# A spare square root ahead of the squares, another order of products in a period, and the second norm ahead of the fifth key job's copy

## The chip, the cores and the metric

The kernel runs on one core of one Trainium2 chip. The metric is device time in microseconds (us), the median of several executions. TensorE multiplies matrices, VectorE and ScalarE copy products out of the accumulators (PSUM banks) and do the arithmetic of norms and softmax, GpSimd scales the softmax rows, and SyncE issues the transfers.

## The reference

One layer on 16 sequences of 64 tokens (1024 tokens of 512 numbers, fp32), with a residual sum after each of three parts:

```
x = x + cross_attention(layernorm(x), ctx)       # 16 heads of 32, causal softmax
x = x + latent_attention(layernorm(x))           # 20 heads: a = h @ [q_a; kv_a].T,
                                                 # rms_norm of its first 192 and next 128 columns,
                                                 # rotary on the last 64, causal softmax, o_w
x = x + moe(layernorm(x))                        # 64 experts, 6 of them per token, and a shared FFN
```

The rms_norm divides by the square root of a mean of squares: `x * rsqrt(mean(x*x) + eps) * w`.

## The kernel before

The tokens are cut into eight tiles of 128 (t = 0 to 7). The attention part is one hand-written list, `STEPS`, which every engine walks in the same order, each doing its own share of a step. `first_steps` brings tile 0 through the cross attention; then `period(t)` runs eight times and does the latent attention of tile t beside the cross attention of tile t+1 and the first jobs of tile t+2. `last_steps` does the shared FFN and the routing, and behind it a loop runs over the experts, two by two, with weights that arrive in four buffers.

A "job" is a group of products into one of five PSUM banks, taken in rotation by the job's number (`JB = 5`). TensorE waits until the bank's last content was copied (`wait_copied`); the copying engine waits until the bank is filled (`wait_filled`). The names that matter here:

- `a`: the joint projection of a tile, 128x384. ScalarE squares its two parts with a running sum (lines 578 and 579) and takes two square roots (581, 582); VectorE does the rotary part (748 to 752) as soon as the sums are there, then waits for the roots, takes reciprocals (754) and scales the bank into `an` (755 to 757). The last of these frees the bank. `aT` turns `an` over (line 930).
- `K0` to `K4`: the keys of four heads each, in two banks (x is copied by ScalarE, y by VectorE): products of full 128x128 shape (line 1023), then of 64x128 (line 1028).
- `S b0`, `S b1`, `S b2`: scores of eight, eight and four heads (1072: 128x64 shape, 1076: 64x64), with mask, maximum and difference on VectorE (679, 682, 683) and exp on ScalarE (543). `R b0` and so on: sum and reciprocal on VectorE (687, 688), the multiplication on GpSimd (464). `Tb0` and so on: turning the rows over (line 951). `Ab0` and so on: rows times values (line 1047, 64x64). `S a0` to `Aa1` are the same of the cross attention (scores: line 1063, 128x64).
- `v2_0` to `v2_2` (line 939) and `v` (903): values, 128x64 shape. `xT`, `x2T`, `x3T` (line 910): normed rows turned over. `q` (916), `k` (898), `o` (921), `o2` (945, ten products of 512 columns): full shape.
- `stat` and `norm` of ln1, ln2, ln3: VectorE takes mean and variance (653, 654), ScalarE the root (537), VectorE the reciprocal and the normed rows (657, 664).

ScalarE's exp and its square root live in different tables; the build puts a table load ahead of an instruction that lacks its own.

Of the kernel before, what the change touches and what calls it, by code (L numbers as in the profile page):

```python
# [62 lines left out]
def pairs_of(name):  # L63

    n = int(name[1])
    return range(4 * n, min(4 * n + 4, XH // 2 if name[0] == "a" else MH // 2))


def job(t, *names):
    return [("job", n, t) for n in names]  # L70


def both(t, *names):
    return [("job", n + half, t) for n in names for half in "xy"]


def score(t, name):
    return [("S", name, t)]


def rest(t, name):
    return [("R", name, t)]


def norm(t, name, *between):
    return [("stat", name, t), *between, ("norm", name, t)]
# [11 lines left out]
def period(t):  # L98

    nxt, pre = t + 1 < NT, t + 2 < NT  # L100
    o = score(t + 1, "a0") if nxt else []
    if t:
        o += [("norm", "ln3", t - 1)]
    o += both(t, "K0")
    if nxt:
        o += rest(t + 1, "a0") + score(t + 1, "a1")
    o += both(t, "K1")
    if t:
        o += job(t - 1, "x3T")
    if nxt:  # L110
        o += rest(t + 1, "a1") + job(t + 1, "Ta0")
    o += job(t, "v2_0") + score(t, "b0") + both(t, "K2")
    if nxt:
        o += job(t + 1, "Ta1")
    o += rest(t, "b0") + both(t, "K3")
    if pre:
        o += [("stat", "ln1", t + 2)]
    if nxt:
        o += both(t + 1, "Aa0", "Aa1")
    o += job(t, "v2_1") + score(t, "b1")  # L120
    if pre:
        o += [("norm", "ln1", t + 2)]
    if nxt:
        o += job(t + 1, "o") + [("stat", "ln2", t + 1)]
    o += job(t, "Tb0")
    if nxt:
        o += [("norm", "ln2", t + 1)]
    o += both(t, "K4") + rest(t, "b1") + job(t, "v2_2")
    if nxt:
        o += job(t + 1, "x2T")  # L130
    o += score(t, "b2") + both(t, "Ab0") + job(t, "Tb1") + rest(t, "b2")
    if nxt:
        o += job(t + 1, "a")
    else:
        o += job(t, "gl0")
    o += both(t, "Ab1")
    if pre:
        o += job(t + 2, "xT", "k") + job(t, "Tb2") + job(t + 2, "q") + job(t + 1, "aT") + both(t, "Ab2") + job(t + 2, "v")
    elif nxt:
        o += job(t, "g00", "Tb2", "g01") + job(t + 1, "aT") + both(t, "Ab2") + job(t, "g02")  # L140
    else:
        o += job(t, "u00", "Tb2", "gt0") + [("exps", 0, t)] + job(t, "u01") + both(t, "Ab2") + job(t, "u02") + [("top", 0, t)]
    o += job(t, "o2") + [("stat", "ln3", t)]
    if not nxt:
        o += [("norm", "ln3", t)] + job(t, "d0", "d1", "x3T", "d2", "d3")
    return o
# [28 lines left out]
def build(nc, x, ctxT, consts, wqT, wkvT, woutT, waT, lnw, mw, qrT, wvbT, woT,  # L175
# [5 lines left out]
    with hold:  # L181
# [13 lines left out]
        small = sb("small", [P, 64])  # L195
# [79 lines left out]
        std = {n: small[:, 12 + k:13 + k] for k, n in enumerate(LN)}  # L275
        rstd = {n: small[:, 15 + k:16 + k] for k, n in enumerate(LN)}
        ss, rms, rrms = (small[:, 18 + 2 * k:20 + 2 * k] for k in range(3))
        lnw_all = small[:, 24:28]
        mx8, sum8, rsum8 = small[:, 32:40], small[:, 40:48], small[:, 48:56]
        mx, den, rden = (sb(n, [P, 3, 8]) for n in ("mx", "den", "rden"))  # L280

# [36 lines left out]
        def bank_of(name, t):  # L318
            return job_bank[NTH["job"][name, t] % JB]

        def wait_filled(eng, name, t):
            n = NTH["job"][name, t]
            eng.wait_ge(filled[n % JB][0], n // JB + 1)
# [198 lines left out]
        def _(act):  # L522
# [6 lines left out]
            def step(kind, name, t):  # L529
                def to(dst, src=None):  # L530

                    wait_filled(act, name, t)
                    copies(nc.scalar.copy(dst, bank_of(name, t)[:, :] if src is None else src), name, t)  # L533

                if kind == "stat":
                    act.wait_ge(ln_var[name][0], t + 1)
                    nc.scalar.activation(std[name], mv[name][:, 1:2], ACT.Sqrt, bias=eps5).then_inc(ln_std[name][0], 1)
                elif kind == "S":
                    n, w = NTH["S"][name, t], 2 * SQ * len(pairs_of(name))
                    wait_unit(act, masked_ready, name, t)  # L540
                    if n >= 3:
                        wait_filled(act, "T" + UNITS[n - 3][0], UNITS[n - 3][1])
                    nc.scalar.activation(probs[:, n % 3, 0:w], masked[:, n % 2, 0:w], ACT.Exp, scale=scale_of[name[0]]).then_inc(exp_done[0], 1)  # L543
                elif kind == "job":
                    if name[0] == "A" and name[3] == "x":
                        m, bank = pairs_of(name[1:3]), bank_of(name, t)
                        if name[1] == "a":
                            of = slice(m.start // 2, m.stop // 2)
                            to(cT[0:P // 2, of], bank[0:P // 2, 0:2 * P].rearrange("p (a b) -> p a b", b=P))
                        else:  # L550
                            to(c2T[0:DV, m.start:m.stop], bank[0:DV, 0:len(m) * P].rearrange("p (a b) -> p a b", b=P))
                    elif name[0] == "M" and name[2] == "x":
                        m, heads = int(name[1]), bank_of(name, t)[:, 0:2 * QR].rearrange("p (a b) -> p a b", b=QR)
                        of = slice(2 * m, 2 * m + 2)
                        wait_filled(act, name, t)
                        nc.scalar.copy(MT[:, of, 0:P], heads[:, :, 0:P])
                        copies(nc.scalar.copy(MT[:, of, 2 * P:2 * P + QR - P], heads[:, :, P:QR]), name, t)
                    elif name[0] == "K" and name[2] == "x":
                        to(kk[:, 2 * int(name[1])], bank_of(name, t)[:, 0:2 * QR])
                    elif name == "k":  # L560
                        to(flat(kT))
                    elif name == "q":
                        to(flat(qT))
                    elif name == "v":
                        to(v)
                    elif name == "xT":
                        to(flat(xnT))
                    elif name == "x2T":
                        to(flat(x2T))
                    elif name == "x3T":  # L570
                        to(x3nT[:, :, tokens(t)], bank_of(name, t)[:, :].rearrange("p (k t) -> p k t", t=P))
                    elif name[0:2] == "v2":
                        m = pairs_of("b" + name[3])
                        to(v2[:, m.start * P:m.stop * P], bank_of(name, t)[:, 0:len(m) * P])
                    elif name == "a":
                        bank = bank_of(name, t)
                        wait_filled(act, name, t)
                        nc.scalar.activation(junk[:, 0:QR], bank[:, 0:QR], ACT.Square, accum_out=ss[:, 0:1])
                        nc.scalar.activation(junk[:, QR:QR + KL], bank[:, QR:QR + KL], ACT.Square, accum_out=ss[:, 1:2]).then_inc(rms_sum[0], 1)
                        act.wait_ge(rms_sum[0], t + 1)  # L580
                        nc.scalar.activation(rms[:, 0:1], ss[:, 0:1], ACT.Sqrt, bias=eps6, scale=1.0 / QR)
                        nc.scalar.activation(rms[:, 1:2], ss[:, 1:2], ACT.Sqrt, bias=eps6, scale=1.0 / KL).then_inc(rms_std[0], 1)
                    elif name[0:2] == "gl":
                        to(lgT[0:E], bank_of(name, t)[0:E, :])
                    elif name[0] == "g" and name[1] != "t":
                        wait_filled(act, name, t)
                        hid = (hid_first, hid_second)[int(name[1])]
                        copies(nc.scalar.activation(hid[:, int(name[2])], bank_of(name, t)[:, :], ACT.Silu), name, t)

                elif kind == "exps":  # L590
                    of = slice(name * NT // 2, (name + 1) * NT // 2)
                    wait_copied(act, (f"gt{name}", t))
                    nc.scalar.activation(ex[:, of], lg[:, of], ACT.Exp).then_inc(lg_exp[0], 1)
# [282 lines left out]
        def _(pe):  # L876
# [10 lines left out]
            def one_bank(name, t):  # L887
                bank = bank_of(name, t)

                def ready(*names):  # L890

                    wait_copied(pe, *((m, t) for m in names), NTH["job"][name, t] - JB)
# [47 lines left out]
                                      start=True, stop=True)  # L940
                elif name == "o2":
                    loads("wo")
                    ready(*(f"A{u}{half}" for u in B_UNITS for half in "xy"))
                    for k in range(MH // 2):
                        last = mm(bank[:, :], c2T[:, k], WoT[:, k], start=k == 0, stop=k == MH // 2 - 1)  # L945
                elif name[0] == "T":
                    n, w = NTH["S"][name[1:], t], len(pairs_of(name[1:]))
# [276 lines left out]
```

## Time and profile before

| | us |
|---|---|
| median of three runs | 846.76 (846.68 to 847.88) |
| the profiled execution, its own time | 847.99 |
| its span in the trace | 846.2 |
| mean granted share of TensorE's clock | 0.992 |

The attention takes the span up to about 456 us, the shared FFN and the routing up to about 518 us, the experts the rest. A row of a timeline gives start, duration, engine, line and, in brackets, how long the engine stood idle before it and who ended that. Matmul rows overlap: the end of one is later than the start of the next, so the distance from start to start tells what a job takes. The number behind x counts matmul passes, two to an fp32 product.

### The profile page before, as it was taken

Reading aid. Unit: us, or ns where it says so; the run is one execution under the profiler, and the core shown is the slowest. Engines: PE = TensorE matmul, PEld = TensorE weight load, DVE = VectorE, ACT = ScalarE, POOL = GpSimd, SP = SyncE. Lnnn points to the kernel's source line nnn. Section 1 sums busy time; section 2 is a strip of 40 time slices with the busy share of each in tenths; the row PEclk is TensorE's granted clock in tenths of the full one; section 3 lists DMA queues with packets and bytes.
Section 4 is the critical chain, followed back from the end, with each engine's and each line's share of the span. In section 5 each row is a group of like instructions: output and inputs, shape, how many; then the busy total and the mean of one; then the engine's idle time right before and its main releaser. Section 6 shows DMA issues by size and latency. Waiting matters only on the chain.

```text
span 846.2 us, 15738 instructions
## 1 busy us (share of the span) xinstructions
PE 796.5 (94%) x6176; PEld 559.2 (66%) x6176; DVE 388.8 (46%) x875; ACT 248.4 (29%) x462; POOL 256.3 (30%) x221
## 2 busy tenths in 40 slices
PE   5899999999999999999999999999999999999981
PEld 4667667666767757675654466787788777777750
DVE  1557374673737657374346852342333323323324
ACT  2335344261534525234221301222222212212200
POOL 2201112112121201110001423565655555555430
PEclk9999999999999999999999999999999999999996
DMA  9741000000000000030000706999999999999848
GB/s 341 273 170 57 1 14 2 14 2 13 2 2 13 2 13 2 1 100 33 13 1 13 273 1 233 371 322 331 325 328 340 335 325 318 334 326 335 272 102 280
DMA packets 46918, 131.86 MB, mean 156 GB/s; under 512 B 8690, under 2 KB 10226, under 8 KB 46864
## 3 DMA queue, kind: packets, MB, share of 16 engines
q1 hardware_dynamic: 32672, 106.16, 33.8%
q0 software_dynamic: 14192, 24.94, 13.0%
q8 instruction: 39, 0.64, 0.3%
q14 instruction: 15, 0.12, 0.0%
HBM read 114.53 MB, written 24.90 MB: 165 GB/s over the span
## 4 chain that ended last, share of the span: by engine, by line
PE 78%; DMA 14%; DVE 3%; ACT 2%; issue 2%; SPq 1%; POOL 0%; DVEq 0%; POOLq 0%; ACTq 0%
PE s_all L1118 13%; DMA arena<-experts_w 10%; PE job_bank L945 8%; PE job_bank L1023 7%; PE job_bank L980 5%; PE job_bank L1131 5%; PE job_bank L1028 4%; PE job_bank L921 3%; PE job_bank L916 3%; PE job_bank L1047 3%; PE job_bank L1134 3%; PE job_bank L926 2%; PE job_bank L988 2%; PE s_all L1072 2%; PE job_bank L939 2%; PE job_bank L951 2%
## 5 line engine op out<-in xcount | busy, mean ns | idle before, releaser
L1118 PE MATMUL s_all<-arena 128*128 128x128 f32 x1536 | 182.9, 276 | 4.3 <-ACT arena L603 2.8
L1118 PEld LDWEIGHTS s_all<-arena 128*128 128x128 f32 x1536 | 176.5, 192 | 7.3 <-issue 5.0
L502 POOL DMA_INDIRECT sums<-arena x63 | 99.9, 1585 | 122.2 <-DVE arena L834 81.5
L464 POOL TENSOR_TENSOR arena<-arena,rden 128x512 f32<-128x512 f32 (+1 forms) x40 | 38.2, 956 | 324.3 <-DVE rden L688 324.3
L533 ACT COPY arena<-job_bank 128x512 f32<-128x512 f32 (+3 forms) x146 | 71.0, 503 | 87.9 <-PE job_bank L916 28.2
L493 POOL DMA_INDIRECT arena<-x3n_rows,arena x64 | 67.2, 1049 | 41.3 <-issue 35.7
L642 DVE COPY arena<-job_bank 128x384 f32<-128x384 f32 (+4 forms) x120 | 67.8, 570 | 18.7 <-PE job_bank L1028 10.0
L603 ACT COPY arena<-job_bank 128x512 f32<-128x512 f32 x64 | 37.4, 586 | 122.0 <-PE job_bank L1104 121.8
L613 ACT ACTIVATE arena<-s_all 64x384 f32<-64x384 f32 x64 | 31.0, 484 | 143.7 <-PE s_all L1118 143.7
L945 PE MATMUL job_bank<-arena 128*128 128x512 f32 x160 | 70.6, 596 | 0.0
L834 DVE TENSOR_SCALAR arena<-job_bank,arena 128x512 f32<-128x512 f32 x64 | 45.1, 746 | 55.2 <-PE job_bank L1134 31.2
L1023 PEld LDWEIGHTS job_bank<-arena 128*128 128x128 f32 x480 | 56.7, 191 | 9.2 <-issue 8.9
L1023 PE MATMUL job_bank<-arena 128*128 128x128 f32 x480 | 62.6, 280 | 0.0
L1131 PE MATMUL job_bank<-arena 128*128 128x512 f32 x128 | 60.3, 593 | 1.4 <-issue 1.4
L945 PEld LDWEIGHTS job_bank<-arena 128*128 128x128 f32 x160 | 29.9, 190 | 37.7 <-issue 37.3
L821 DVE TENSOR_TENSOR arena<-arena,s_all 64x256 f32<-64x256 f32 x32 | 13.5, 423 | 85.6 <-ACT arena L613 85.6
L743 DVE TENSOR_TENSOR x_all<-x_all,job_bank 128x512 f32<-128x512 f32 x16 | 11.0, 687 | 76.5 <-PE job_bank L945 67.2
L543 ACT ACTIVATE arena<-arena 128x512 f32<-128x512 f32 (+1 forms) x40 | 23.5, 588 | 75.5 <-DVE arena L683 75.5
L1104 PEld LDWEIGHTS job_bank<-cst,arena 128*128 128x128 f32 x256 | 28.3, 141 | 25.8 <-issue 24.6
L472 POOL TENSOR_TENSOR arena<-arena,cst 128x512 f32<-128x512 f32 x32 | 32.3, 1041 | 37.1 <-ACT arena L533 37.1
L980 PE MATMUL job_bank<-x3nT,arena 128*128 128x512 f32 x96 | 43.6, 600 | 0.0
L1104 PE MATMUL job_bank<-cst,arena 128*128 128x128 f32 x256 | 40.2, 280 | 1.7 <-DVE x_all L740 1.1
(126 smaller groups left out, 1049.5 us busy)
## 6 DMA issues: line engine op xcount, KB each, us to landing
arena<-experts_w SPq DMA_DIRECT2D x64, 640.0 KB, 10.6
arena<-experts_w SPq DMA_DIRECT2D x64, 512.0 KB, 7.5
arena<-mw SPq DMA_DIRECT2D x5, 960.0 KB, 15.8
arena<-woT SPq DMA_DIRECT2D x1, 2560.0 KB, 11.2
sums<-arena SPq DMA_DIRECT2D x8, 256.0 KB, 10.4
x3n_rows<-arena SPq DMA_DIRECT2D x8, 256.0 KB, 2.0
sums<-x_all SPq DMA_DIRECT2D x2, 1024.0 KB, 9.2
arena<-sums SPq DMA_DIRECT2D x2, 1024.0 KB, 7.0
```

The source lines that it names most:

```text
L464: nc.gpsimd.tensor_tensor(p, p, rden[:, n % 3, 0:heads].unsqueeze(2).to_broadcast([P, heads, SQ]), ALU.mult).then_inc(norm_done[0], 1)
L493: nc.gpsimd.indirect_dma_start(gx[:, e % G], None, x3n_rows, bass.IndirectOffsetOnAxis(row_of[:, e:e + 1], 0), bounds_check=TOK - 1, oob_i ...
L502: nc.gpsimd.indirect_dma_start(sums[e % 2], bass.IndirectOffsetOnAxis(row_of[:, e:e + 1], 0), eo[:, e % G], None, bounds_check=TOK - 1, oo ...
L533: copies(nc.scalar.copy(dst, bank_of(name, t)[:, :] if src is None else src), name, t)
L642: copies(nc.vector.tensor_copy(dst, bank_of(name, t)[:, :] if src is None else src), name, t)
L834: nc.vector.tensor_scalar(eo[:, r % G], eo_bank[r % 2][:, :], w, None, ALU.mult).then_inc(eo_ready[0], 1)
L945: last = mm(bank[:, :], c2T[:, k], WoT[:, k], start=k == 0, stop=k == MH // 2 - 1)
L980: last = mm(bank[:, :], w[:, k, m * P:(m + 1) * P], x3nT[:, k, h * 512:(h + 1) * 512], start=k == 0, stop=k == KD - 1)
L1023: mm(bank[par][:, of], MT[:, m + par, of], klT, start=c == 0, stop=False)
L1104: last = nc.tensor.transpose(turn_bank[r % 2][:, k * P:(k + 1) * P], gx[:, r % G, k * P:(k + 1) * P], ident)
L1118: last = mm(gu_bank[r % 2][:, m * P:(m + 1) * P], w[:, k, m], gxT[:, r % 2, k * P:(k + 1) * P], start=k == 0, stop=k == KD - 1)
L1131: mm(eo_bank[par][:, :], hid_e[:, (2 * q + par) % 4, 0:P], w_pair[q][:, of:of + D], start=True, stop=False)
```

## The change

Three things. In `a`, ScalarE takes a square root of a constant, into a spare column, before it waits for the bank. In `period`, `norm ln2` follows `stat ln2` at once, `Tb0` comes behind `K4` and `v2_2` behind `x2T`; at the period's end `aT` comes behind `Ab2`, and `v` behind `o2`. And `o2` waits for the last pairs' copies (`Ab2`) only before its ninth product, since `Ab2` now stands one short job ahead of it.

```
@@ period(t)
     if nxt:
-        o += job(t + 1, "o") + [("stat", "ln2", t + 1)]
-    o += job(t, "Tb0")
-    if nxt:
-        o += [("norm", "ln2", t + 1)]
-    o += both(t, "K4") + rest(t, "b1") + job(t, "v2_2")
+        o += job(t + 1, "o") + norm(t + 1, "ln2")
+    o += both(t, "K4") + job(t, "Tb0") + rest(t, "b1")
     if nxt:
         o += job(t + 1, "x2T")
-    o += score(t, "b2") + both(t, "Ab0") + job(t, "Tb1") + rest(t, "b2")
+    o += job(t, "v2_2") + score(t, "b2") + both(t, "Ab0") + job(t, "Tb1") + rest(t, "b2")
...
     if pre:
-        o += job(t + 2, "xT", "k") + job(t, "Tb2") + job(t + 2, "q") + job(t + 1, "aT") + both(t, "Ab2") + job(t + 2, "v")
+        o += job(t + 2, "xT", "k") + job(t, "Tb2") + job(t + 2, "q") + both(t, "Ab2") + job(t + 1, "aT")
...
     o += job(t, "o2") + [("stat", "ln3", t)]
+    if pre:
+        o += job(t + 2, "v")
@@ scalar, job "a"
                         bank = bank_of(name, t)
+                        nc.scalar.activation(root_ahead, eps6, ACT.Sqrt)
                         wait_filled(act, name, t)
@@ tensor, job "o2"
-                    ready(*(f"A{u}{half}" for u in B_UNITS for half in "xy"))
+                    ready(*(f"A{u}{half}" for u in B_UNITS[0:2] for half in "xy"))
                     for k in range(MH // 2):
+                        if k == pairs_of("b2").start:
+                            wait_copied(pe, *((f"Ab2{half}", t) for half in "xy"))
                         last = mm(bank[:, :], c2T[:, k], WoT[:, k], start=k == 0, stop=k == MH // 2 - 1)
```

In the changed file the lines behind the edits move by a few numbers (the squares are 579 and 580 there, `o2` is 948, the transposes 954).

**ScalarE around the squares of `a`**, in the first period. Before:

```order
L533 COPY arena<-job_bank0 64x512
L578 ACTIVATE arena,small<-job_bank3 128x192
L579 ACTIVATE arena,small<-job_bank3 128x128
L581 ACT_TABLE_LOAD
L581 ACTIVATE small<-small,cst 128x1
L582 ACTIVATE small<-small,cst 128x1
```

and changed:

```order
L532 COPY arena<-job_bank0 64x512
L577 ACT_TABLE_LOAD
L577 ACTIVATE small<-cst 128x1
L579 ACTIVATE arena,small<-job_bank3 128x192
L580 ACTIVATE arena,small<-job_bank3 128x128
L582 ACTIVATE small<-small,cst 128x1
L583 ACTIVATE small<-small,cst 128x1
```

The table load moved from behind the squares to ahead of them, with one more root; the number of loads is the same.

**VectorE from the residual sum behind `o` to the sum of `R b1`.** Before (`Tb0`'s copy is the one out of bank 3, `K4y`'s the one out of bank 0):

```order
L743 TENSOR_TENSOR x_all<-x_all,job_bank2 128x512
L653 BN_STATS small<-x_all 128x6
L654 BN_AGGR small<-small 128x2
L642 COPY arena<-job_bank3 128x512
L657 RECIPROCAL small<-small 128x1
L664 TENSOR_SCALAR arena<-x_all,small 128x512
L642 COPY arena<-job_bank0 128x384
L687 TENSOR_REDUCE den<-arena 128x8
L688 RECIPROCAL rden<-den 128x8
```

and changed:

```order
L744 TENSOR_TENSOR x_all<-x_all,job_bank2 128x512
L654 BN_STATS small<-x_all 128x6
L655 BN_AGGR small<-small 128x2
L658 RECIPROCAL small<-small 128x1
L665 TENSOR_SCALAR arena<-x_all,small 128x512
L643 COPY arena<-job_bank4 128x384
L643 COPY arena<-job_bank0 128x512
L688 TENSOR_REDUCE den<-arena 128x8
L689 RECIPROCAL rden<-den 128x8
```

`Tb0`'s copy went from the place between the variance and the reciprocal to the place behind the norm and `K4y`.

**TensorE at a period's end**, from `q` to the first product of the next period. Before (`aT`, `Ab2`, `v`, `o2`, `S a0`):

```order
L916 MATMUL job_bank<-arena 128x128 x16
L930 MATMUL job_bank<-cst,arena 128x128 x4
L1047 MATMUL job_bank<-arena 64x64 x8
L903 MATMUL job_bank<-arena 64x256 x4
L945 MATMUL job_bank<-arena 128x512 x10
L1063 MATMUL s_all<-arena 64x256 x4
```

and changed:

```order
L917 MATMUL job_bank<-arena 128x128 x16
L1050 MATMUL job_bank<-arena 64x64 x8
L931 MATMUL job_bank<-cst,arena 128x128 x4
L948 MATMUL job_bank<-arena 128x512 x10
L904 MATMUL job_bank<-arena 64x256 x4
L1066 MATMUL s_all<-arena 64x256 x4
```

`aT` and `o2` now stand together in full shape, `v` and `S a0` together in the shape with 64 columns.

## Rows read from the trace of the kernel before

**Rows 1.** The page: the span.

```profile
span 846.2 us, 15738 instructions
```

**Rows 2.** Waits of TensorE up to 520 us: us in total, times, longest.

```profile
PE job_bank L951 <- DVE arena L757: 6.7, 6, 1.1
```

**Rows 3.** Timeline of TensorE near the fourth period's end: `Tb2`.

```profile
239.89 0.44 PE L951 MATMUL job_bank<-cst,arena 128*128 128x128 f32 x2 [1.11 <-DVE arena L757]
```

**Rows 4.** Timeline of ScalarE there: `Ab0x`'s copy, squares, load, root.

```profile
233.89 0.56 ACT L533 COPY arena<-job_bank 64x512 f32<-64x512 f32 x1
236.26 0.33 ACT L578 ACTIVATE arena<-job_bank 128x192 f32<-128x192 f32 x1 [1.81 <-PE job_bank L926]
...
236.96 1.28 ACT L581 ACT_TABLE_LOAD   x1
238.26 0.29 ACT L581 ACTIVATE small<-small,cst 128x1 f32<-128x1 f32 x1
```

**Rows 5.** Timeline of VectorE there: rotary part, reciprocals, last scaling.

```profile
236.98 0.23 DVE L748 TENSOR_TENSOR arena<-job_bank,cst 128x64 f32<-128x64 f32 x1 [1.46 <-ACT arena L579]
...
238.77 0.17 DVE L754 RECIPROCAL small<-small 128x2 f32<-128x2 f32 x1 [0.98 <-ACT small L582]
...
239.50 0.34 DVE L757 TENSOR_SCALAR arena<-job_bank,small 128x128 f32<-128x128 f32 x1
```

**Rows 6.** Timelines of ScalarE and VectorE in the first steps: roots and scaling of tile 0.

```profile
50.18 0.29 ACT L581 ACTIVATE small<-small,cst 128x1 f32<-128x1 f32 x1
...
50.18 0.23 DVE L748 TENSOR_TENSOR arena<-job_bank,cst 128x64 f32<-128x64 f32 x1 [4.18 <-ACT arena L579]
...
51.63 0.34 DVE L757 TENSOR_SCALAR arena<-job_bank,small 128x128 f32<-128x128 f32 x1
```

**Rows 7.** Timeline of TensorE, third period: jobs of 128x64 shape and their followers.

```profile
194.26 1.08 PE L903 MATMUL job_bank<-arena 128*64 128x256 f32 x8
195.27 8.85 PE L945 MATMUL job_bank<-arena 128*128 128x512 f32 x20
...
211.91 1.08 PE L939 MATMUL job_bank<-arena 128*64 128x256 f32 x8
213.08 1.08 PE L1072 MATMUL s_all<-arena 128*64 128x256 f32 x8
...
221.17 1.08 PE L939 MATMUL job_bank<-arena 128*64 128x256 f32 x8
222.08 1.03 PE L1072 MATMUL s_all<-arena 128*64 128x256 f32 x8
```

**Rows 8.** Timelines ahead of `S b0`: ScalarE's copy of `K1x`; scores and mask of `S a0`.

```profile
212.36 0.46 ACT L533 COPY arena<-job_bank 128x384 f32<-128x384 f32 x1
...
204.05 1.08 PE L1063 MATMUL s_all<-arena 128*64 128x256 f32 x8
...
205.71 0.67 DVE L679 TENSOR_TENSOR arena<-s_all,cst 128x512 f32<-128x512 f32 x1
```

**Rows 9.** Timelines of VectorE, GpSimd and TensorE, from `ln2`'s variance to `Tb1`.

```profile
228.83 0.18 DVE L654 BATCH_NORM_AGGREGATE small<-small 128x2 f32<-128x6 f32 x1
228.93 0.66 DVE L642 COPY arena<-job_bank 128x512 f32<-128x512 f32 x1
229.50 0.15 DVE L657 RECIPROCAL small<-small 128x1 f32<-128x1 f32 x1
...
231.61 1.04 POOL L464 TENSOR_TENSOR arena<-arena,rden 128x512 f32<-128x512 f32 x1 [11.19 <-DVE rden L688]
...
232.99 0.66 PE L951 MATMUL job_bank<-cst,arena 128*128 128x128 f32 x4
```

**Rows 10.** Timelines elsewhere: an unhindered reciprocal; the last period's GpSimd and `Tb1`.

```profile
411.65 0.16 DVE L657 RECIPROCAL small<-small 128x1 f32<-128x1 f32 x1 [0.36 <-ACT small L537]
...
428.94 1.04 POOL L464 TENSOR_TENSOR arena<-arena,rden 128x512 f32<-128x512 f32 x1 [6.68 <-DVE rden L688]
...
430.13 0.63 PE L951 MATMUL job_bank<-cst,arena 128*128 128x128 f32 x4
```

More of the change, by code:

```diff
@@ L277, in build @@
         ss, rms, rrms = (small[:, 18 + 2 * k:20 + 2 * k] for k in range(3))
-        lnw_all = small[:, 24:28]
+        lnw_all, root_ahead = small[:, 24:28], small[:, 28:29]
         mx8, sum8, rsum8 = small[:, 32:40], small[:, 40:48], small[:, 48:56]
```

## The prediction

> **What bounds the kernel now.** I read the list of TensorE's waits first. In the whole attention part one wait comes back in every period in which tile t+2 is worked on: six times 1.1 us in front of `Tb2`, ended by VectorE's line 757 [rows 2, 3]. Otherwise TensorE's rows follow each other without holes, so TensorE's own order of products is the path, and a microsecond gained in a period is gained at the end. Behind the attention the expert loop waits for weights in its second half, but each load starts from TensorE's own release of a buffer, so those waits move along with the start; I take the shift one to one. The reader is to see in the timelines of the three engines how that one wait comes about, and which job stands how close behind it.
>
> **The spare root.** `Tb2` needs the bank of `a`. VectorE frees it with line 757, which ends at 239.50 + 0.34 = 239.84, and `Tb2` starts at 239.89 [rows 3, 5]. Before that VectorE stood idle 0.98 us for the roots [rows 5], and ScalarE spent 1.28 us on a table load between squares and roots [rows 4]. The change puts that load ahead of the squares. What the chain takes with the table at hand can be read off tile 0, where the preceding root belongs to `ln2` and no load stands in between: from line 748 to the end of 757 it is 51.63 + 0.34 - 50.18 = 1.79 us [rows 6], against 239.84 - 236.98 = 2.86 us here [rows 5]. The difference is 1.07 us, just under the wait of 1.11. It is less than the 1.28 of the load because VectorE's rotary part then becomes what the reciprocals follow. Six times 1.07 is **6.4 us**. In the seventh and eighth period a job of the shared FFN stands between `a`'s followers and `Tb2`, and none of the six listed waits is there [rows 2], so nothing comes back.
>
> What hides the load is ScalarE's idle time ahead of the squares, 1.81 us [rows 4]. `Ab0x`'s copy ends at 233.89 + 0.56 = 234.45; load (1.28) and root (0.29) then run to about 236.05, and the bank is full at about 236.26. So 0.2 us are left. If the cover were gone altogether, the gain would be nothing and no less. Squares run with the square root's table in place (tile 0 has no load between them [rows 6]), so no second load comes, and the order list of the changed build shows none.
>
> Here a rule of the notes speaks against the change, and it can be left out of what follows. After the load the root starts at 238.26, 0.02 us behind the load's end at 238.24 [rows 4]. The Trainium skill, "ScalarE: Activation LUTs", section What ACT_TABLE_LOAD costs, gives a table switch 1283 ns and another 1380 ns of drain, 2.66 us in all. The trace agrees with the first figure and shows nothing of the second. By the page the sum would lose most of its largest term; by the row it keeps it.
>
> **The order at the period's end.** Between `q` and the next period's `K0` the sequence of shapes has one change fewer. What leaving a shape costs: `v`, eight passes of 256 columns, takes 195.27 - 194.26 = 1.01 us when full shape follows, and `v2_1`, the same work, 222.08 - 221.17 = 0.91 when its own shape follows [rows 7]. That is 0.10 for leaving; entering is worth between nothing and the same. I take 0.15 for a change, bounds 0.10 and 0.20: six times, **0.9 us** (0.6 to 1.2). The split wait of `o2` costs nothing: the last pairs' copies have eight products of 512 columns as cover (8.85 us for ten [rows 7]). Without the split, `o2` would wait about a copy's 0.56 less `aT`.
>
> **`v` behind `o2`.** `v` keeps TensorE busy for its microsecond between `o2` and `S a0`, and VectorE uses it for the residual sum and statistics of ln3. In the profile these delay the mask of `S a0` to 205.71 [rows 8]; its scores are there at 204.05 + 1.08 = 205.13, so the chain mask, exp, `R a0`, `S a1`, exp, `K1x`'s copy comes some 0.5 us earlier. Who waits for it: `K1x`'s copy ends at 212.82 [rows 8], and `S b0` starts at 213.08, 1.17 us behind `v2_0`, where the same pair of jobs is 0.91 apart for `S b1` [rows 7]. This hidden wait of 0.26 goes, in the six periods that have such a predecessor: **1.5 us**, taking this one for all six, bounds 0 and, if the 0.5 us of lead are all of use somewhere, 3.0; I stay near the row. ScalarE's copy of `v` now stands between ln3's root and exp's table load; that pushes the load by a copy but the mask chain still ends later than the load.
>
> **The second norm and `Tb0`.** VectorE copies `Tb0` now in the 0.49 us (229.50 - 229.01) in which it waits for ln2's root [rows 9]. The change takes the copy out, and it costs its whole 0.57 (228.93 to 229.50) behind the norm. The reciprocal comes 0.36 behind the variance where nothing delays it [rows 10], so at 229.37, 0.13 earlier. `R b1` is thus 0.44 later, GpSimd's multiplication runs to 231.61 + 1.04 + 0.44 = 233.09, and `Tb1`, which follows a multiplication by 0.15 (428.94 + 1.04 to 430.13 [rows 10]), starts at 233.24 instead of 232.99 [rows 9]. So here the change **costs 0.25 us** in each of seven periods, 1.8 us. One change of shape fewer on TensorE (`Tb0` and `x2T` together, `v2_2` and `S b2` together) is worth nothing, because `Tb1` waits for GpSimd and not for TensorE; `x2T`, which waits for the norm a little, lies ahead of that wait too. Bounds: if `Tb1` were not held, the period would gain the 0.15 of the shape, and if VectorE got no earlier start, it would cost 0.4; seven times, from a gain of 1 to a cost of 2.8. The last period has no norm there; `Tb0` behind `K4` delays `R b1`, for which `Tb1` already waits [rows 10]: 0.15, bounds 0 and 0.57.
>
> **The sum.** -6.4 - 0.9 - 1.5 + 1.8 + 0.15 = -6.85, say 6.9 us. The profiled execution took 847.99 with a span of 846.2 [rows 1]; it would become 841.1 with a span of 839.3. The median of the runs is 1.2 lower than that execution: 846.76 - 6.9 = **839.8 us**.
>
> **Rivals.** (A) The delay at `Tb1` doesn't come, since VectorE or GpSimd has more room than I read: the 1.95 us of cost go and seven changes of shape (1.05) are gained, 836.8 us. For it: only 0.25 us decides. Against: the two engines' rows are gapless from the norm to the multiplication. (B) The hidden wait in front of `S b0` stays, as `K1x`'s copy is held by another thing: 1.5 less, 841.3 us. For it: the list of waits calls most of it "issue". (C) The load is not hidden: something of 1.4 us stands behind it, so the squares come 1.2 us late, the roots end where they ended before, and the largest term shrinks to 0.15 x 6: 846.76 - 0.9 - 0.9 - 1.5 + 1.95 = 845.4 us. This is the page's drain as a mechanism of this kernel; against it stands the 0.02 us of rows 4. (D) Slower: the norm now stands in VectorE's queue ahead of `K4y`, `Tb0` and `R b1`, all of which wait for ScalarE's root of ln2. If that root's table load (1.28) no longer falls into ScalarE's idle time before the variance, all three are 1.28 late and `Tb1` with them: seven times, +9.0, 848.9 us. It decides against the change from a delay of 1.0 us of the root on (6.9 / 7). Against it: the exp ahead of that load is not moved.
>
> **How the numbers follow.** Forecast 0.75, A 0.08, B 0.08, C 0.04, D 0.03, anything else 0.02. The range goes from 837.2 to 842.2: the forecast with its bounds (the shape term 0.3, the `S b0` term 1.5 up and 1.5 down, the `Tb1` term 1 up and 2.8 down, not all on one side) and B. A measurement of this kernel can tell about 0.2%, 1.7 us, from no change. Faster by more holds the forecast, A and B and most of the rest: 0.93; within it C and some of the rest: 0.04; slower D: 0.03.
>
> **What would show it.** `Tb2`'s idle time falls from 1.11 to about 0.05, and the last scaling ends 1.8 us behind the start of the rotary part. Squares start at once when the bank is full; a table load stands between `Ab0x`'s copy and the spare root. `S b0` follows `v2_0` by 0.91. New waits appear in front of `x2T` (about 0.2, by VectorE's line 665) and `Tb1` (about 0.2, by GpSimd). A period gets about 1.1 us shorter. I am wrong if `Tb1` shows no wait (A), if the squares start late (C), or if the experts' part gets longer by what the attention lost.

## The result

The changed kernel takes 839.72 us in the median of six runs (838.32 to 843.38), against 848.41 (846.68 to 852.01) for the kernel before on the same chips; the ratio is 0.9906 with an interval of 0.9885 to 0.9928. The three runs of the kernel before that stood ahead of the prediction had a median of 846.76, and the forecast of 839.8 was counted down from there.

The page of the changed kernel:

```profile
span 837.9 us, 15760 instructions
...
PE 794.2 (95%) x6176; PEld 560.3 (67%) x6176; DVE 389.7 (47%) x875; ACT 250.7 (30%) x470; POOL 256.3 (31%) x221
```

The 470 instructions of ScalarE are eight more than before, the spare roots, and the span is 8.3 us shorter than in [rows 1]. TensorE's waits between 60 and 440 us, the eight periods, are one line in the list now, where [rows 2] has six waits of 1.1. The list counts idle time behind the modelled end of the row before, and leaves out the shortest; two small new waits, which are not in it, are read below from start to start.

```profile
PE job_bank L954 <- POOL arena L463: 0.5, 1, 0.5
```

TensorE's timeline where the kernel before has [rows 3] and [rows 9], from `o` (L922) to `q` (L917):

```profile
219.70 3.70 PE L922 MATMUL job_bank<-arena 128*128 128x512 f32 x8
...
225.54 0.66 PE L954 MATMUL job_bank<-cst,arena 128*128 128x128 f32 x4
226.33 0.63 PE L911 MATMUL job_bank<-cst,arena 128*128 128x128 f32 x4
...
228.18 1.11 PE L1050 MATMUL job_bank<-arena 64*64 64x64 f32 x32
229.34 0.63 PE L954 MATMUL job_bank<-cst,arena 128*128 128x128 f32 x4
229.81 2.75 PE L927 MATMUL job_bank<-arena 128*128 128x384 f32 x8
...
235.15 0.44 PE L954 MATMUL job_bank<-cst,arena 128*128 128x128 f32 x2
235.42 3.74 PE L917 MATMUL job_bank<-arena 128*128 128x128 f32 x32
```

From `a` (L927) to `q` it takes 235.42 - 229.81 = 5.61 us. That is 1.08 less than before, where `Tb2` starts at 239.89 after its wait. In front of `x2T` (L911) there are 0.79 us from `Tb0`'s start, where four transposes take 0.49: a new wait of 0.30 us, ended by the norm. And `Tb1` starts 1.16 us behind `Ab0` (L1050), 1.04 in the kernel before (231.95 to 232.99): another 0.12, ended by GpSimd's multiplication.

```profile
225.64 0.55 DVE L665 TENSOR_SCALAR arena<-x_all,small 128x512 f32<-128x512 f32 x1
...
228.16 1.04 POOL L463 TENSOR_TENSOR arena<-arena,rden 128x512 f32<-128x512 f32 x1 [11.71 <-DVE rden L689]
```

Both follow what they wait for by 0.14 us: 226.19 to 226.33, and 229.20 to 229.34.

ScalarE and VectorE around the squares, the counterpart of [rows 4, 5]:

```profile
230.12 0.56 ACT L532 COPY arena<-job_bank 64x512 f32<-64x512 f32 x1
230.70 1.28 ACT L577 ACT_TABLE_LOAD   x1
232.00 0.20 ACT L577 ACTIVATE small<-cst 128x1 f32<-128x1 f32 x1
232.60 0.33 ACT L579 ACTIVATE arena<-job_bank 128x192 f32<-128x192 f32 x1 [0.40 <-PE job_bank L927]
...
233.31 0.23 DVE L749 TENSOR_TENSOR arena<-job_bank,cst 128x64 f32<-128x64 f32 x1 [1.55 <-ACT arena L580]
...
234.04 0.15 DVE L755 RECIPROCAL small<-small 128x2 f32<-128x2 f32 x1
...
234.75 0.34 DVE L758 TENSOR_SCALAR arena<-job_bank,small 128x128 f32<-128x128 f32 x1
```

The load and the spare root are over 0.40 us before the bank is full. The chain from the rotary part to the last scaling takes 234.75 + 0.34 - 233.31 = 1.78 us; the reciprocal follows the rotary part without a wait.

`Tb2`'s wait is shorter by 1.07 us, but it is not gone. The last scaling ends at 235.09 and `Tb2` starts at 235.15, 1.09 us behind `k`'s start at 234.06. Where nothing holds the job behind it, as early in the kernel before, `k` takes 0.89:

```profile
29.43 1.06 PE L898 MATMUL job_bank<-arena 128*128 128x128 f32 x8
30.32 0.60 PE L951 MATMUL job_bank<-cst,arena 128*128 128x128 f32 x4
```

So VectorE's chain still decides when `Tb2` starts. It costs 0.20 us a period, which no list of waits shows, since the row of `k` is drawn 1.06 long.

And from `v2_0` (L940) to `S b0` (L1075), which took 1.17 us in [rows 7]:

```profile
208.23 1.08 PE L940 MATMUL job_bank<-arena 128*64 128x256 f32 x8
209.15 1.03 PE L1075 MATMUL s_all<-arena 128*64 128x256 f32 x8
```

it is 0.92.

### The profile page after: what moved, and what is told of

It reads as the page before. It is cut to its first block, busy times and chain, and to the rows that moved or that the text cites. A ratio compares the mean times of both kernels' runs of the same rounds, so it can differ in the third digit from the quotient of the medians.

```text
span 837.9 us, 15760 instructions
## 1 busy us (share of the span) xinstructions
PE 794.2 (95%) x6176; PEld 560.3 (67%) x6176; DVE 389.7 (47%) x875; ACT 250.7 (30%) x470; POOL 256.3 (31%) x221
## 4 chain that ended last, share of the span: by engine, by line
PE 73%; DMA 20%; DVE 2%; issue 2%; SPq 1%; ACT 0%; POOL 0%; DVEq 0%; POOLq 0%; ACTq 0%
DMA sums<-arena 10%; PE s_all L1121 9%; PE job_bank L948 8%; DMA arena<-experts_w 8%; PE job_bank L1026 7%; PE job_bank L983 5%; PE job_bank L1031 4%; PE job_bank L1050 4%; PE job_bank L922 3%; PE job_bank L917 3%; PE job_bank L1134 3%; PE job_bank L927 2%; PE job_bank L991 2%; PE job_bank L940 2%; PE job_bank L954 2%
## 5 line engine op out<-in xcount | busy, mean ns | idle before, releaser
L1121 PE MATMUL s_all<-arena 128*128 128x128 f32 x1536 | 183.0, 276 | 4.3 <-DMA arena<-experts_w 3.2
L1121 PEld LDWEIGHTS s_all<-arena 128*128 128x128 f32 x1536 | 176.5, 192 | 7.2 <-issue 3.8
L532 ACT COPY arena<-job_bank 128x512 f32<-128x512 f32 (+4 forms) x146 | 72.0, 501 | 84.4 <-PE job_bank L917 26.4
L825 DVE TENSOR_TENSOR arena<-arena,s_all 64x128 f32<-64x128 f32 x32 | 9.3, 290 | 69.8 <-ACT arena L614 69.8
```

Source lines behind the costliest of these rows:

```text
L1121: last = mm(gu_bank[r % 2][:, m * P:(m + 1) * P], w[:, k, m], gxT[:, r % 2, k * P:(k + 1) * P], start=k == 0, stop=k == KD - 1)
```

## How the runs are compared

The medians scatter by a few tenths of a per cent. The trace is finer, so each kernel below also gets its attention part, from the start of tile 0's `a` to the start of the experts' first product, and three stretches that follow each other in each period. For the changed kernel the two ends are these rows (L927, L1121); the kernel before starts them at 46.61 and 518.22:

```profile
46.76 2.82 PE L927 MATMUL job_bank<-arena 128*128 128x384 f32 x8 [0.72 <-issue]
```

```profile
511.07 1.13 PE L1121 MATMUL s_all<-arena 128*128 128x128 f32 x8 [0.39 <-ACT arena L604]
```

Each ratio is to the kernel before as it was measured together with that kernel, not to 846.76: its median was 848.41 beside the changed kernel, 847.99 beside the next three and root and end, and 848.38 beside the others.

| kernel | median us | ratio to before, interval | attention | o to a | a to q | q to K0 | K0 to o |
|---|---|---|---|---|---|---|---|
| before | 846.76 | | 471.6 | 9.84 | 6.69 | 15.52 | 18.50 to 18.81 |
| changed | 839.72 | 0.9906 (0.9885 to 0.9928) | 464.3 | 10.11 | 5.62 | 15.33 | 18.22 to 18.31 |
| root alone | 841.97 | 0.9940 (0.9920 to 0.9961) | 465.2 | 9.84 | 5.62 | 15.52 | 18.51 to 18.82 |
| changed without root | 847.35 | 0.9989 (0.9968 to 1.001) | 470.7 | 10.11 | 6.69 | as changed | as changed |
| period's end alone | 844.65 | 0.9957 (0.9940 to 0.9974) | 468.6 | 9.84 | 6.68 | 15.33 | 18.22 to 18.32 |
| from o to S b2 alone | 850.07 | 1.0021 (1.0003 to 1.004) | 473.7 | 10.11 | 6.69 | as before | as before |
| root and end | 839.70 | 0.9902 (0.9869 to 0.9935) | 462.2 | 9.84 | 5.62 | 15.33 | 18.22 to 18.31 |
| aT back | 842.18 | 0.9921 (0.9896 to 0.9945) | 464.6 | 10.11 | 5.62 | 15.37 | 18.22 to 18.31 |
| o2 waits once | 844.84 | 0.9951 (0.9927 to 0.9975) | 466.2 | 10.11 | 5.62 | 15.56 to 15.74 | 18.22 to 18.31 |
| sum first | 840.40 | 0.9893 (0.9856 to 0.9930) | 463.9 | 10.01 to 10.16 | 5.62 | 15.33 | 18.22 to 18.31 |

The stretches are starts subtracted from starts, in the periods whose shape is common to all. In every kernel the rest of the program, from the experts' first product to the end, takes between 326.3 and 328.8 us.

## The parts apart

**The root alone** (the kernel before with the one instruction, and the spare column that it writes):

```
                         bank = bank_of(name, t)
+                        nc.scalar.activation(root_ahead, eps6, ACT.Sqrt)
                         wait_filled(act, name, t)
```

> The kernel before with the spare square root alone. Theory: the load was on the way to the reciprocals, and what it gave back is the difference of VectorE's chain with and without it, 1.07 us, in six periods: 6.4 us less than before, in the time and in the stretch from the first product to the first product of the experts (500.6 before). Tb2's wait falls from 1.11 to 0.04. Rival 1: the order of the products brings a share of what Tb2 gained; then this kernel gains clearly less than 6. Rival 2: the whole load of 1.28 us counts: 7.7 us.

The attention part is 6.4 us shorter, and nothing else in the table moved. `Tb2` stands 1.09 us behind `k`, as in the changed kernel, and 0.05 behind the last scaling, which ends at 234.65:

```profile
233.61 1.06 PE L900 MATMUL job_bank<-arena 128*128 128x128 f32 x8
234.70 0.44 PE L953 MATMUL job_bank<-cst,arena 128*128 128x128 f32 x2
```

Both rivals fall: the order of the products adds nothing to this term, and the load's full 1.28 us is not paid out.

**Everything but the root:**

```
-                        nc.scalar.activation(root_ahead, eps6, ACT.Sqrt)
                         wait_filled(act, name, t)
```

> The changed kernel without the spare square root. Theory: what is left is the new order, about 1.0 us less than before (7.4 us were measured between the first product and the experts' first for all parts, 6.4 of them by the root). Tb2 waits its 1.1 us again. Rival: root and order help each other (the root's load finds its room only in the new order), then the parts alone add up to less than the whole: this one at 0 and the root alone under 6.

0.9 us less than before in the attention part, and a ratio that does not differ from 1. The parts add up: 6.4 and 0.9 are the 7.3 of the whole.

**The period's end alone:**

```
-        o += ... job(t, "Tb2") + job(t + 2, "q") + job(t + 1, "aT") + both(t, "Ab2") + job(t + 2, "v")
+        o += ... job(t, "Tb2") + job(t + 2, "q") + both(t, "Ab2") + job(t + 1, "aT")
...
     o += job(t, "o2") + [("stat", "ln3", t)]
+    if pre:
+        o += job(t + 2, "v")
```

and `o2`'s split wait, as in the change.

> The kernel before with the new order at the period's end alone (aT behind Ab2, v behind o2, split wait of o2). Theory: 2.4 to 2.8 us less than before: one change of shape of 0.15 to 0.2 us and the hidden wait of about 0.26 us in front of S b0, in six periods. S b0 follows v2_0 by 0.91 us where it was 1.17. Rival: only the shape counts and the copy of K1x stays late: 0.9 to 1.2 us.

3.0 us, a little more than the upper end of what I had written. The table divides it: 0.19 us between `q` and `K0` (the change of shape), and 0.19 to 0.50 between `K0` and the next `o` (0.31 in the mean). From start to start, the first part is made of `v` and `o2`, each 0.10 shorter, `S a0` 0.05, `aT` 0.04, and `q` 0.10 longer, as it now stands ahead of another shape. The second part is `S b0`: it starts 0.15 to 0.41 us sooner behind `v2_0` (0.26 in the mean) and itself takes 0.96 instead of 1.01. ScalarE's timeline of this kernel at the beginning of the period, the exp and the copy ahead of `S b0`:

```profile
212.22 0.63 ACT L545 ACTIVATE arena<-arena 128x512 f32<-128x512 f32 x1 [2.97 <-DVE arena L685]
212.75 0.46 ACT L535 COPY arena<-job_bank 128x384 f32<-128x384 f32 x1
```

and TensorE's (`K0` is L1027 at 205.97, `S b0` L1076):

```profile
205.97 1.61 PE L1027 MATMUL job_bank<-arena 128*128 128x128 f32 x12
...
212.81 1.08 PE L941 MATMUL job_bank<-arena 128*64 128x256 f32 x8
213.72 1.03 PE L1076 MATMUL s_all<-arena 128*64 128x256 f32 x8
```

`K1x`'s copy begins 212.75 - 205.97 = 6.78 us behind `K0`; in the kernel before it was 212.36 - 205.07 = 7.29. The half microsecond of lead is there, and TensorE could take 0.2 to 0.5 of it by period, no more than the copy had cost it.

**From o to S b2 alone:**

```
-        o += job(t + 1, "o") + [("stat", "ln2", t + 1)]
-    o += job(t, "Tb0")
-    if nxt:
-        o += [("norm", "ln2", t + 1)]
-    o += both(t, "K4") + rest(t, "b1") + job(t, "v2_2")
+        o += job(t + 1, "o") + norm(t + 1, "ln2")
+    o += both(t, "K4") + job(t, "Tb0") + rest(t, "b1")
     if nxt:
         o += job(t + 1, "x2T")
-    o += score(t, "b2") + ...
+    o += job(t, "v2_2") + score(t, "b2") + ...
```

> The kernel before with the new order from o to S b2 alone. Theory: a cost, 0.26 us from o to a in each of seven periods and some tenths in the last, about 2.0 us more than before. Tb1 starts 0.15 us behind GpSimd's multiplication. Rival: the change of shape saved there (0.15 a period) outweighs the delay: 1 us less than before.

This part of the change is a loss: 2.1 us in the attention part, 0.26 a period from `o` to `a`, and a time above that of the kernel before (ratio 1.0021, interval just above 1). The rest, 0.3, is the last period, where `Tb1` waits for GpSimd; the changed kernel has the same wait there, the 0.5 of its list.

**Root and end, without that part** (the changed kernel with the lines above put back):

> The changed kernel with the steps from o to S b2 put back in their old order. Theory: the second norm ahead of K4's copy and Tb0 behind K4 cost 0.25 us a period, seven times, and 0.15 to 0.5 in the last: this kernel is 1.9 to 2.3 us faster than the changed one, about 9.3 us under the one before in the attention part. Rival: the order by shape gains there too, then this one is slower than the changed kernel by about 1 us.

As expected in the trace, 9.4 us under the kernel before and 2.1 under the changed one. The medians of the two kernels, 839.70 and 839.72, were alike, though; they had been measured apart, so both were run again side by side. That is below.

## The period's end and the way to Tb1 in detail

**aT put back** ahead of `Ab2`, all else as changed:

```
-        ... job(t + 2, "q") + both(t, "Ab2") + job(t + 1, "aT")
+        ... job(t + 2, "q") + job(t + 1, "aT") + both(t, "Ab2")
```

> The changed kernel with aT put back ahead of Ab2, v staying behind o2. Theory: the number of changes of shape is the same (q and aT together, then Ab2, then o2), and the split wait covers Ab2's copies: no difference from the changed kernel within 0.5 us. So the gain at the period's end is v's, not aT's. Rival: aT ahead of o2 is what saves the change of shape, then this kernel is 0.9 to 1.2 us slower than the changed one.

The attention part is 0.3 us longer than the changed kernel's, 0.04 per period between `q` and `K0`. So `aT`'s new place is worth next to nothing; what the period's end gains is `v`'s move. The number of changes of shape is the same here: `q` is 0.10 shorter again, with `aT` behind it, and `o2` 0.10 longer, without `aT` ahead of it.

**o2 with one wait:**

```
-                    ready(*(f"A{u}{half}" for u in B_UNITS[0:2] for half in "xy"))
+                    ready(*(f"A{u}{half}" for u in B_UNITS for half in "xy"))
                     for k in range(MH // 2):
-                        if k == pairs_of("b2").start:
-                            wait_copied(pe, *((f"Ab2{half}", t) for half in "xy"))
```

> The changed kernel with o2 waiting for all copies before its first product. Theory: o2 comes 0.49 us behind Ab2's last product, the copies of Ab2 end about 0.1 us later than that: 0.15 to 0.35 us of wait in front of o2 in each of six periods, 1 to 2 us slower than the changed kernel. Rival: aT alone covers the copies, no difference.

1.9 us longer than the changed kernel, 0.23 to 0.41 per period. Here `aT` (L931) to `o2` (L946) is 0.62 us, and `o2` starts 0.05 behind the end of VectorE's copy of `Ab2y`:

```profile
241.83 0.66 PE L931 MATMUL job_bank<-cst,arena 128*128 128x128 f32 x4
242.45 8.85 PE L946 MATMUL job_bank<-arena 128*128 128x512 f32 x20
251.23 1.08 PE L904 MATMUL job_bank<-arena 128*64 128x256 f32 x8
```

```profile
241.97 0.43 DVE L643 COPY arena<-job_bank 64x256 f32<-64x256 f32 x1 [3.57 <-PE job_bank L1048]
```

With the split wait it is 0.49 (239.70 to 240.19 in the changed kernel). From the start of `o2` to that of `v` there are 8.78 us (242.45 to 251.23) against 8.68 (240.19 to 248.87), another 0.10, which makes the 0.23 of this period. Without the split wait, more than half of the 0.50 that `v`'s move gains per period is spent: the two edits belong together.

**R b1 ahead of Tb0's copy** on VectorE, TensorE's order unchanged:

```
-    o += both(t, "K4") + job(t, "Tb0") + rest(t, "b1")
+    o += both(t, "K4") + rest(t, "b1") + job(t, "Tb0")
```

> The changed kernel with VectorE's work of R b1 put ahead of its copy of Tb0; TensorE's order stays. Theory: Tb1 waits for the chain copy, sum, reciprocal, multiplication; this takes a copy of 0.57 us out of it, so Tb1's wait goes: 0.14 us in seven periods and about 0.5 in the last, 1.3 to 1.5 us faster than the changed kernel, if Ab0 doesn't wait for Tb0's copy instead (that would end about 0.1 us before Ab0 begins). Rival: the cost from o to a is x2T's wait for the norm, which stays: no difference.

Only 0.4 us instead of 1.3 to 1.5. `Tb1`'s wait went, in the last period too, but two things took its place. In the last period `Ab0` (L1050) waits for `Tb0`'s copy; it follows L1079 by 0.53 us where 0.27 is usual, 0.05 behind the copy's end at 421.73:

```profile
421.25 0.45 PE L1079 MATMUL s_all<-arena 64*64 64x128 f32 x8
421.78 1.15 PE L1050 MATMUL job_bank<-arena 64*64 64x64 f32 x32
```

```profile
421.09 0.64 DVE L643 COPY arena<-job_bank 128x512 f32<-128x512 f32 x1
```

In three others it is 0.38:

```profile
178.82 0.45 PE L1079 MATMUL s_all<-arena 64*64 64x128 f32 x8
179.20 1.15 PE L1050 MATMUL job_bank<-arena 64*64 64x64 f32 x32
```

```profile
178.31 0.64 DVE L643 COPY arena<-job_bank 128x512 f32<-128x512 f32 x1
```

The copy is the likely cause there too, but that is not shown: it ends 0.12 to 0.13 us behind the start of L1079, and it does so as well in the four periods in which `Ab0` comes at 0.27. And where `Ab0` does not wait, `o` to `a` is still 10.01 at the least and not 9.84: that is `x2T`'s wait of 0.30 less the 0.15 of the change of shape.

## The better version, side by side

> The changed kernel, unaltered, beside the next one on the same chip. Theory: about 7.3 us under the kernel before, as in its first runs.

> The kernel with root and period's end changed, and the steps from o to S b2 in their old order, again. Its attention part, counted from the first a, was 2.1 us shorter than the changed kernel's, yet the medians of the first runs, taken in different calls, were alike (839.70 and 839.72). Theory: the 2.1 us are real and show in the medians of one call: 2 us under the changed kernel. Rival: the experts' part gives them back (it waits for weights that come no sooner), then the medians are alike again and the stretch from the experts' first product to the end is 2 us longer in each profile.

Measured together on one chip, the changed kernel took 841.71 us (840.74 to 843.09; ratio 0.9921, interval 0.9904 to 0.9938) and the kernel with the old order from `o` to `S b2` 838.01 (837.93 to 838.66; ratio 0.9881, 0.9864 to 0.9899). The attention parts are 464.3 and 462.2 us again, and the part behind them 327.2 and 326.3: nothing is given back. Of the 3.7 us between the medians 2.1 are the order's. Where the rest comes from can be seen only in the profiled executions, whose spans are 4.2 us apart: 2.1 in the attention part, 0.9 behind it, within the scatter of that part, and 1.2 ahead of the first `a`. The last of these lies ahead of the periods, so it is not the order's either. The first `q`, 32 passes of 128 columns, in the changed kernel:

```profile
14.39 5.58 PE L917 MATMUL job_bank<-arena 128*128 128x128 f32 x32 [0.77 <-ACT arena L532]
...
41.12 3.73 PE L917 MATMUL job_bank<-arena 128*128 128x128 f32 x32
```

and in the other:

```profile
14.95 3.81 PE L920 MATMUL job_bank<-arena 128*128 128x128 f32 x32 [0.77 <-ACT arena L535]
...
39.91 3.73 PE L920 MATMUL job_bank<-arena 128*128 128x128 f32 x32
```

The same job takes 1.8 us more (it began 0.6 sooner, which leaves the 1.2). In both executions the row of the first `k`, 8 passes, is 2.04 to 2.05 us long, and later ones are 1.06, about twice as fast. The trace's record of the granted clock begins at the upper level (2.4 GHz), at 18.11 us in the first execution and at 13.96 in the second, after TensorE's first products in both; what the clock was before that is worked out from the durations (the views show full clock there for want of a record). If it was half of that (1.2 GHz), the first execution did 18.11 - 14.39 = 3.72 us of this `q` at half speed, which is 1.86 of its 3.73, and the other 1.87 at full speed: 5.59 in all, against the 5.58 of the row. So the clock rose before this `q` in one execution and within it in the other. Both kinds occur with the same kernel (the changed one had 3.81 in its first profile), so a comparison of two profiles has to start behind this.

**The norm as before, v2_2 behind x2T alone:**

```
-    o += both(t, "K4") + rest(t, "b1") + job(t, "v2_2")
+    o += both(t, "K4") + rest(t, "b1")
     if nxt:
         o += job(t + 1, "x2T")
-    o += score(t, "b2") + ...
+    o += job(t, "v2_2") + score(t, "b2") + ...
```

on top of root and end.

> The kernel of the run before, with v2_2 behind x2T alone taken over from the change (Tb0 stays ahead of K4, the norm behind Tb0). Saves one change of shape on TensorE, 0.15 us, and lets x2T follow K4 at once, while the norm ends at the same time. Theory: the way from o to x2T is VectorE's and ScalarE's (sum, statistics, root, norm), so x2T waits 0.3 to 0.45 us where it waited nothing, and o to a takes 0.1 to 0.3 us more in each of seven periods: 1 to 2 us slower than the run before. Rival: the norm is there in time, then 1 us faster.

840.57 us (839.85 to 841.61) against 838.01, and 464.3 us of attention against 462.2: 0.29 more from `o` to `a`. TensorE stands in front of `x2T` (L914) until VectorE's norm (L668) is done at 225.85 + 0.55 = 226.40:

```profile
225.21 0.94 PE L1034 MATMUL job_bank<-arena 64*128 64x128 f32 x12
226.54 0.63 PE L914 MATMUL job_bank<-cst,arena 128*128 128x128 f32 x4 [0.40 <-DVE arena L668]
```

```profile
225.85 0.55 DVE L668 TENSOR_SCALAR arena<-x_all,small 128x512 f32<-128x512 f32 x1
```

`v2_2` in the old order was what TensorE did in that time.

## Why the prediction was right, point by point

- **What bounds the kernel.** Right: what was gained in the periods came out at the end one to one. The attention part lost 7.3 us and the rest of the program stayed within its own scatter of 326.3 to 328.8.
- **The number.** That 839.8 and 839.72 agree to 0.1 us is luck. The forecast was 6.9 us off a kernel before of 846.76; measured were 8.7 off 848.41 (6.1 to 9.8 by the interval), and 6.6 off 848.29 when the changed kernel was measured again (841.71). What can be compared with the sum is the attention part, 7.3 us less.
- **The spare root.** Forecast 1.07 in each of six periods from tile 0's chain, 6.4 in sum; measured 1.07 and 6.4, alone and within the whole. The difference of the two chains was the right measure because the chain still ends last in front of `Tb2`, 0.20 us later than `k` alone would let it start; that the listed wait was 1.11 and the gain just under it says nothing about what is left. The cover was 0.40 us rather than 0.2, since the squares came 1.92 us behind the end of `Ab0x`'s copy instead of 1.81 and the spare root took 0.20 instead of 0.29.
- **The drain of rival C.** The Trainium skill, "ScalarE: Activation LUTs", section What ACT_TABLE_LOAD costs, has 1380 ns behind a load. The root starts at 232.00, 0.02 us behind the load's end, and the squares were not late. The trace decides against the second figure here.
- **The period's end.** Forecast 0.15 for a change of shape, measured 0.19. The forecast 0.26 for the hidden wait came from one period out of six; the six went from 0.15 to 0.41, and their mean is 0.26 as well, so that one period happened to stand for all. The remaining 0.05 a period is `S b0` itself, 0.96 instead of 1.01, which the sum did not have. Together 3.0 us instead of 2.4: the mechanism held, the change of shape was sized low by 0.04 and this term was missing.
- **The split wait** costs nothing, as said, and without it `o2` would wait 0.23 to 0.41 us a period more. The prediction had "a copy's 0.56 less `aT`", which is nearly nothing; it left out the time from `aT`'s start to the copy's start (0.14 in the rows of that run) and from its end to `o2` (0.05).
- **The second norm and Tb0.** Forecast a cost of 0.25 a period, measured 0.26. Within it I had put `x2T`'s wait at about 0.2 and `Tb1`'s at the same; `x2T`'s is 0.30, and 0.12 was left for `Tb1`. The prediction said that `x2T`'s wait lies ahead of `Tb1`'s and doesn't count beside it; the run with the sum first shows that 0.17 of cost is left when `Tb1` no longer waits. Two waits stood one behind the other.
- **The last period.** Forecast 0.15, measured 0.30 (5.59 us from the end of `S b1` to `Tb1` before, 422.98 - 417.09 = 5.89 after).
- **The sum.** -6.4, -3.0, +1.8 and +0.3 make -7.3 us; the forecast had -6.4, -2.4, +1.8 and +0.15. The difference of 0.45 us is the period's end, 0.6 too low, less the last period, 0.15 too low.
- **The length of a period.** The sign "about 1.1 us shorter" doesn't fit the prediction's own terms, which make 1.07 + 0.15 + 0.26 - 0.25 = 1.23; from `a` to the next `a` the fourth period went from 284.11 - 233.48 = 50.63 to 279.17 - 229.81 = 49.36 us.
- **The rivals.** A was excluded by `Tb1`'s and `x2T`'s rows, B by `S b0` at 0.92 us behind `v2_0`, C by the squares, D by the reciprocal of ln2, in front of which VectorE stood 0.36 us, as in [rows 10], and no more.

## What to carry to other kernels

Here a table load that sat between a result and the instruction that waits for it could be moved into idle time by one spare instruction of the same table, since the engine had 1.81 us of idle time for 1.57 us of load and root; how much that gives is read from a place where the table happened to be loaded already, not from the load's length. Grouping products by shape was worth 0.15 to 0.19 us here for each change of shape saved, and it is lost where the regrouping takes away the job that covered another engine's chain: before two jobs change places, ask what the one in front was hiding. A change of three parts should be run in its parts even when the whole is faster: here the third part cost 2.1 of the 9.4 us that the other two brought.

## What the runs showed that I had not expected

TensorE's first `q` took 3.81 us in some profiled executions and 5.57 to 5.66 in others, with the changed kernel and with root and end in both groups, as the clock rose before it or within it. That is nearly as much as the third part of the change.

In the kernel whose `aT` was put back, the profiled execution had a mean granted clock of 0.988 where the others have 0.991 to 0.993, and its ratio to before, 0.9921, lies further from the changed kernel's first, 0.9906, than the 0.3 us of its attention part account for. The trace shows where the clock went: from 28.8 to 35.6 us the granted clock was at the lower level (1.2 GHz). TensorE had stood 2.01 us for a copy just before, ahead of its row at 27.30, as it does at the same place in the kernel before, where the clock did not fall. The stretch from the first `q` to the first `a` takes 34.8 us there and 32.2 in the changed kernel's profile. This tells of one execution; the two intervals overlap, and of the other five runs there is no trace, so how much of the ratio it explains stays open. It may also be why medians scatter: with one wait in front of `o2`, the four runs with a granted clock of 0.987 or 0.988 have spans of 843.7 to 844.9 us, the other six 838.9 to 843.7. So a part of the distance between that kernel's median and the changed one's may be the clock's; the wait's own share is the 1.9 us of the attention part.
